# Gate broadcast loads of the first half batches issued from ScalarE's DMA queue instead of SyncE's

**Profile.** One profiled execution on the slowest core, in us unless ns is written; L12 is line 12 of the kernel. 1 busy time (PEld: TensorE's weight loads), 2 busy tenths in 40 slices (PEclk: granted clock), 3 DMA queues, 4 the chain that ended last, 5 costly groups with the idle time before them and its releaser, 6 DMA issues.

```text
span 900.6 us, 15890 instructions
## 1 busy us (share of the span) xinstructions
PE 872.3 (97%) x4872; PEld 815.8 (91%) x4872; DVE 637.1 (71%) x1946; ACT 224.1 (25%) x567; POOL 127.2 (14%) x335
## 2 busy tenths in 40 slices
PE   6699999999999999999999999999999999999998
PEld 5599999989999899998999899999899989999996
DVE  6788867767586776866768577775767767575674
ACT  5522312213121222212222132222312112121121
POOL 5121111211011110111102011110111201011100
PEclk9779999999999999999999999999999999999999
DMA  9836415053141531416214261234415142040302
GB/s 307 298 120 167 150 49 143 27 156 126 49 131 39 150 120 61 119 47 179 91 51 130 70 185 61 78 91 119 159 38 138 44 131 96 26 107 27 106 25 94
DMA packets 68194, 96.96 MB, mean 108 GB/s; under 512 B 10905, under 2 KB 34105, under 8 KB 67874
## 3 DMA queue, kind: packets, MB, share of 16 engines
q1 hardware_dynamic: 67554, 95.18, 35.7%
q10 hardware_dynamic: 576, 1.05, 0.3%
HBM read 77.07 MB, written 19.14 MB: 107 GB/s over the span
## 4 chain that ended last, share of the span: by engine, by line
issue 66%; PE 20%; POOLq 9%; POOL 3%; DMA 1%; DVE 1%; ACT 0%; DVEq 0%; SPq 0%; ACTq 0%
PE psQ L1316 11%; PE psM L1417 2%; POOLq L617 2%; POOLq L597 2%; PE psO L1417 2%; POOLq L620 2%; PE psQ L1417 1%; POOL limit L600 1%; POOLq L614 1%; POOLq L599 1%; POOLq L622 1%; POOL pow_out L623 1%; POOL pow_tmp L613 1%; DMA merge_lo<-merge_scratch 1%; PE psO L1262 0%
## 5 line engine op out<-in xcount | busy, mean ns | idle before, releaser
L1316 PE MATMUL psQ<-Wqkv_hi,hT_hi 128*128 128x384 f32 (+1 forms) x1024 | 352.2, 344 | 3.9 <-DVE acc L1015 2.5
L1316 PE MATMUL psQ<-Wqkv_lo,hT_hi 128*128 128x384 f32 (+1 forms) x1024 | 347.9, 340 | 0.0
L1316 PE MATMUL psQ<-Wqkv_hi,hT_lo 128*128 128x384 f32 (+1 forms) x1024 | 347.7, 340 | 0.0
L1018 DVE SCALAR_TENSOR_TENSOR acc<-psQ,RW,acc 128x192 f32<-128x192 f32 x448 | 164.7, 411 | 120.7 <-PE psQ L1316 118.8
L1316 PEld LDWEIGHTS psQ<-Wqkv_hi,hT_hi 128*128 128x128 f32 x1024 | 194.1, 190 | 10.3 <-issue 2.6
L1316 PEld LDWEIGHTS psQ<-Wqkv_lo,hT_hi 128*128 128x128 f32 x1024 | 194.3, 190 | 4.6
L1316 PEld LDWEIGHTS psQ<-Wqkv_hi,hT_lo 128*128 128x128 f32 x1024 | 193.9, 189 | 0.0
L612 POOL TENSOR_TENSOR pow_tmp<-b_mv,eps 128x1 f32<-128x1 f32 x32 | 8.1, 254 | 675.1 <-DVE b_mv L971 675.1
L837 ACT ACTIVATE mixedT_hi<-spread 128x512 fp32r<-128x512 f32 x64 | 40.5, 632 | 189.9 <-DVE spread L1192 144.9
L1417 PE MATMUL psO<-Wo_hi,mixedT_hi 128*128 128x512 f32 x120 | 51.6, 430 | 0.2 <-DVE mixedT_lo L1180 0.2
L1417 PE MATMUL psO<-Wo_hi,mixedT_lo 128*128 128x512 f32 x120 | 47.2, 393 | 0.0
(11 more groups left out here) (206 smaller groups left out, 1307.1 us busy)
## 6 DMA issues: line engine op xcount, KB each, us to landing
spread<-gates_scratch SPq DMA_DIRECT2D x30, 512.0 KB, 6.9
X<-in_x SPq DMA_DIRECT2D x32, 256.0 KB, 2.6
x_scratch<-X SPq DMA_DIRECT2D x32, 256.0 KB, 2.0
resid<-x_scratch SPq DMA_DIRECT2D x32, 256.0 KB, 4.6
out<-resid SPq DMA_DIRECT2D x32, 256.0 KB, 2.1
merge_hi<-merge_scratch SPq DMA_DIRECT2D x28, 256.0 KB, 2.9
merge_lo<-merge_scratch SPq DMA_DIRECT2D x28, 256.0 KB, 3.7
XT<-in_x_t SPq DMA_DIRECT2D x27, 256.0 KB, 3.1
```

Of the source, the lines that this page charges most:

```text
L1018: dve.scalar_tensor_tensor(out=acc[e][:], in0=src, scalar=w, in1=acc[e][:], op0=ALU.mult, op1=ALU.add).then_inc(expert_added, 1)
L1316: last = pe.matmul(psQ[g % 4][:, 0:first_col(g) + PW], a[:, c * P:(c + 1) * P], w[:, c, E + g * PW - first_col(g):E + (g + 1) * PW], start ...
```

**Timings so far.**

| what | value |
| --- | --- |
| time, median of 3 runs | 902.26 us |
| profiled execution, its own time | 902.29 us |
| its span | 900.6 us |
| TensorE (PE) busy | 872.3 us, 97% |
| TensorE weight loads (PEld) busy | 815.8 us, 91% |
| VectorE (DVE) busy | 637.1 us, 71% |
| ScalarE (ACT) busy | 224.1 us, 25% |
| GpSimd (POOL) busy | 127.2 us, 14% |
| DMA queue q1, share of 16 engines' span | 35.7% |
| DMA queue q10, share of 16 engines' span | 0.3% |

**Computes.**

```
x = x + xattn(ctx, layernorm(x), mask, W_merge, b_merge)
h = layernorm(x)
rw = softmax over open experts of (norm(h) @ norm(sim) - sigmoid(gates))     # [b, t, 16]
q, k, v = [sum_e rw[..., e] * (h @ proj_e) for proj in (q_proj, k_proj, v_proj)]
attn = softmax(causal(q @ k.T / 8)) @ v                                      # [b, t, 64]
x = x + sum_e (attn * rw[..., e]) @ o_proj_e
```

**Modification.** The function that loads the broadcast gates is given to ScalarE too, and the load of the first half of each batch is issued there, at the same slot 16 with the same two waits. The loads of the second halves, and the four small ones of the last half, stay on SyncE's queue.

```diff
@@ SyncE, body, slot k
-                        if qkv and k == SPREAD_SLOT:
-                            load_spread(b, 0)
                         if lead and qkv and k == SPREAD_1_SLOT:
                             load_spread(b - 1, 1)
@@ ScalarE
+                def load_spread(b, h):
+
+                    gate = gates_dram[bass.ds(b, 1), h].rearrange("a e l -> (a e) l")
+                    half = 2 * b + h
+                    parts = [gate[part:part + E - 1:2, :].partition_broadcast(DH) for part in range(2)]
+                    if not is_first(b) or h:
+                        act.wait_ge(mix_lo, 4 * half)
+                    act.wait_ge(st_gates, 16 * half + 16)
+                    for part in range(2):
+                        act.dma_start(spread[part * DH:(part + 1) * DH, :, :], parts[part]).then_inc(spread_in, 16)
@@ ScalarE, body, slot k
+                        if qkv and k == SPREAD_SLOT:
+                            load_spread(b, 0)
                         if attn and job(SCALE_AT, k, b) is not None:
```

**Estimate beforehand.** The prediction took TensorE to bound the kernel. It summed 0 us from the issues, 0 from the landing and 0 to -1 from the merge wait, and forecast 902.1 us, 8 times in 10 between 900.9 and 903.7 us.

**After the run.** The edit hardly moved the run time (-0.4%).

The changed kernel takes 898.03 us (median of 7 runs, 897.86 to 898.89) where the kernel before, run beside it, takes 902.26 us (median of 7 runs, 900.80 to 905.41). The ratio is 0.996, with a 95% interval of 0.9944 to 0.9976: a small gain, 4.2 us, that is clear of the noise. The times of the changed kernel also lie closer together, within 1.0 us against 4.6 us.

What follows compares the result with a forecast made beforehand.

Steps and rivals of the forecast that it cites:

- What bounds the kernel: Whole kernel: TensorE, busy for 872.3 of 900.6 us, with the slots around the moved load paced by its products.
- the only gain open: TensorE's waits for merge weights: part could go if merge loads no longer queue behind the gates, at most 6.3 us.
- The issue's cost: ScalarE after its copy of V: two issues of 1.44 us fit a 5.00 us idle gap, adding 0 us.
- An earlier landing buys nothing: Gates' transfer: may start up to 2.7 us earlier, but its first reader, the mix, runs over 30 us later; 0 us.
- Those waits fall mostly after later loads than this one: TensorE's merge-weight waits, 6.3 us: mostly behind loads later than the moved one, so a gain under 1 us.
- the term for the merge wait: TensorE's waits for merge weights: 0 to -1 us on the path.
- The bytes and their contention stay: DMA engines: both queues share the same engines for data, so bytes and contention were taken as unchanged.
- The mechanism offered for a gain: DMA queues: merge loads would no longer queue behind the gates; at most 6.3 us, expected under 1 us.

**Why the prediction was wrong.**

The forecast was 902.1 us, no change, with a range of 900.9 to 903.7; the changed kernel took 898.03 us, against 902.26 us before. The main cause of the gain: the load of the gates starts 2.9 us earlier than it did, so that less of its 1 MB is still under way when the merge weights of slot 17 (the cross attention's output weights, one slot behind the load's place, slot 16) are issued. In the batch at 400 us the last of the gates landed 4.9 us after that issue before, and 2.0 us after it now; the merge weights land in 3.7 us in place of 6.2, and TensorE's waits for merge weights fall from 6.3 to 2.9 us over the kernel (2.2 us in a second profile).

- **What bounds the kernel** was right: TensorE, busy for 872 of 901 us, so with the same work time could come only from its waits or its clock. One wait touched a DMA, 6.3 us for the merge weights, and the prediction named it as the only gain open.
- **The issue's cost** was right. Two issues cost ScalarE 1.41 us (SyncE: 1.44), inside an idle stretch of 5 us, and the gate exponential behind them was not delayed. Neither of the two waits held ScalarE.
- **"An earlier landing buys nothing"**, the term of 0 us for the landing, was the step that failed; the runs showed 3 to 4 us in its place. It was judged by the transfer's own reader alone, the mix 30 us later, and that reader indeed gained nothing. The one that gained is the reader of the transfer behind it: merge weights issued 4.4 us after the gates, with about 5 us until TensorE wanted them (it stood waiting from 414.8 us).
- **"Those waits fall mostly after later loads than this one"**, which put the term for the merge wait at 0 to 1 us, was wrong, and the trace of the kernel before had the answer. All six waits, 6.3 us, stood at slot 19, for the weights issued in slot 17, just behind the gates' load: 1.38, 1.57, 1.27, 0.44, 1.24 and 0.40 us in batches 1 to 6. A look at where in time they lay would have put up to 6.3 us, not 1, within reach of the change.
- **"The bytes and their contention stay"** took the amount of data for the whole of it. The bytes stayed; when they compete did not. The contention moved to the XT load (the next tile's input, 2.8 to 7.2 us to landing) and the output store ahead of it (2.1 to 7.0 us), and these had slack: ScalarE's copy of XT waited 4 us, but TensorE waited for neither.
- **The mechanism offered for a gain**, that the merge loads no longer queue behind the gates on one queue, was not the one at work. With the gates on ScalarE's queue but issued at the old time the kernel took 903.67 us, as before (902.76 us on that chip), and its merge weights took 5.8 us to land. With the gates on SyncE's queue but issued early from batch 1 on it took 898.46 us, against 902.43 us before and 897.47 us for the changed kernel on that chip. A share of about 1 us for the queue itself is left open; between the profiles of these two kernels there is none (4.4 us gained with the early load on SyncE's queue, 4.1 us in the changed kernel).
- **The size** is bounded from the other side: with the first halves' loads left out in seven of eight batches the kernel took 898.06 us, against 902.76 us before on its chip, so these loads cost some 4 to 5 us in all, and the change took about all of it away. The merge waits that remain, 0.4 to 0.7 us in slot 21 of batches 1 to 5, do not come from these loads: they stand in that kernel too. The fall of the merge waits in the profiles, 3.4 and 4.1 us, is less than the 5.0 us between the medians of the two kernels on a second chip (902.43 and 897.47 us); some of the rest goes with TensorE's granted clock, which was under 0.990 in 13 of 50 runs of the kernel before and in none of the changed kernel's 16. At an equal clock of 0.992 the gain was 3.4 us on that chip (900.89 against 897.47 us). Whether the waits bring the lower clock stays open: in one trace of a kernel with the late load it fell to 0.5 behind a merge wait of 2.5 us, but in the kept trace of the kernel before (0.989) it was low only in the first 55 us.

The Trainium skill, page "DMA: Bandwidth & Descriptors", section "Issuing engines are not separate DMA queues", says that DMAs started from ScalarE, SyncE or GpSimd run on the same 16 engines and interleave, and that issuing from several engines saves only the issuing time. By that rule the choice of queue by itself should change nothing here, and the traces agree: an XT load issued 2.3 us after the gates took 7.2 us with them on the other queue (6.6 in the second profile) and 6.6 us with them on the same queue. What did change here is when the issue is reached, and that was worth about 4 us.

**What to carry to other kernels.**

Moving a DMA to another engine's queue can move its issue in time, since that engine waits for other things (here by 2.9 us); ask first how much earlier or later it starts, and which transfers it will then overlap. Judge that by the readers of its neighbours as well as by its own: list the waits on any DMA by where they lie, and look at what was issued in the few microseconds ahead of each. Here the same gain was had without the other queue, by issuing the large load ahead of the wait that held its present queue; where that put it ahead of a load with less slack, in the first batch, it cost 3.0 us.

**What the runs showed of the hardware.**

A queue of its own did not let small loads pass a large one: 256 KB loads issued 2 to 5 us after a broadcast load of 1 MB took 4.7 to 7.2 us to land from another queue in the batch at 400 us, where the same loads took 2.6 to 3.1 us with no such load ahead of them. The issue of one 512 KB broadcast load took 0.6 to 0.7 us on either engine, but for a few longer ones, against 0.34 us for the 256 KB XT load in that batch and 0.45 us for the low merge weights.

The order of two loads mattered in one batch where their times hardly did: with the gates issued 1.4 us ahead of the XT load in batch 0, TensorE lost 3.0 us in that profile, against 0.6 us with the gates 0.4 us behind it.

The granted clock of TensorE fell to 0.5, the 1.2 GHz level, for 3.4 us in the middle of the kernel in one trace, 1.3 us after TensorE had stood for 2.5 us waiting for merge weights, and that cost about 1.5 us beyond the wait. The kernel before varied by 4.6 to 10.8 us between runs on each chip, and its runs with a granted clock under 0.990 took 3 us more by the median than its others. The changed kernel, whose 16 runs had 0.990 or more, varied by 1.0 us on one chip and by 3.9 us on another, so the clock is not all of the spread.
